# Nineteen identity products, paced by the steps of slot 1's first layer norm, in front of its transposes

### What is the reference?

```python
x = _ln(text + stage1, g1, b1)                   # (x - mean) * rsqrt(var + EPS) * g1 + b1
qc = (x @ wq.T).reshape(Bt, H, Lt, KD)
kc = (images @ wk.T).reshape(Bi, H, Li, KD)
vc = (images @ wv.T).reshape(Bi, H, Li, KD)
attc = _attention(qc, kc, vc, causal=False)
```

### Which lines change?

In front of the transposes of slot 1's step xT of stage C, TensorE gets nineteen matmuls of the 128 x 128 identity with itself. They write the bank that the transposes overwrite next, and nobody reads them. Six start when VectorE has emptied the bank of the output product, five when the moments are ready, eight when the reciprocal deviation is ready. The wait for the scaled X, and the transposes, follow as before. Nothing else changes.

```diff
+            def idle_products(out, n):
+
+                for _ in range(n):
+                    pe.matmul(out[:, 0:P], ID[:, :], ID[:, :], start=True, stop=True)
+
...
                         else:
+                            if blk == "C" and s == 1:
+                                spare = bank_a(s, a)
+                                after_d(s, by_d("OUT", "S", 0, s))
+                                idle_products(spare, 6)
+                                pe.wait_ge(moments[s], LN_NO["S"])
+                                idle_products(spare, 5)
+                                pe.wait_ge(rstd_ready[s], 3 + LN_NO["S"])
+                                idle_products(spare, 8)
                             pe.wait_ge(x_ready[s], {"C": 2, "F": 3, "3": 4}[blk])
```

### What does the profiler show before the change?

One profiled execution on the slowest core, in us unless ns is written; L12 is line 12 of the kernel. 1 busy time (PEld: TensorE's weight loads), 2 busy tenths in 40 slices (PEclk: granted clock), 3 DMA queues, 4 the chain that ended last, 5 costly groups with the idle time before them and its releaser, 6 DMA issues.

```text
span 302.6 us, 4380 instructions; the slowest of 8 cores (294.0 to 302.6 us)
## 1 busy us (share of the span) xinstructions
PE 261.4 (86%) x1632; PEld 185.2 (61%) x1632; DVE 172.7 (57%) x351; ACT 143.3 (47%) x304; POOL 46.1 (15%) x83
## 2 busy tenths in 40 slices
PE   0879998798997979989682699999999998999993
PEld 0744566576653534547562445587898887878682
DVE  4086973478731459866715349762372378989114
ACT  4935796553223365776520336754302503577500
POOL 4330000120001203000102100010050012554402
PEclk9979999999999999999977759999999999999999
DMA  7799200011054576793013170000000000000001
GB/s 138 209 332 323 108 2 0 0 36 33 0 99 40 126 95 63 71 252 159 0 37 35 35 173 0 2 0 2 0 0 3 0 2 0 0 3 2 17 0 52
DMA packets 47598, 18.53 MB, mean 61 GB/s; under 512 B 41754, under 2 KB 45786, under 8 KB 46298
## 3 DMA queue, kind: packets, MB, share of 16 engines
q1 hardware_dynamic: 46858, 17.21, 24.7%
q10 hardware_dynamic: 720, 1.06, 1.4%
HBM read 15.15 MB, written 3.11 MB: 60 GB/s over the span
## 4 chain that ended last, share of the span: by engine, by line
PE 59%; DVE 18%; ACT 9%; DMA 7%; issue 2%; POOL 2%; SPq 1%; POOLq 0%; DVEq 0%; ACTq 0%
PE PA L890 15%; PE PD L890 14%; PE PA L1068 8%; DVE NM L753 4%; PE PD L1044 3%; DVE PB L757 3%; PE PD L1038 3%; PE PA L1076 3%; DMA scratch<-WIDE 2%; PE PD L1030 2%; PE PD L1057 2%; PE PA L1098 2%; DVE X L846 2%; PE PA L928 2%; DMA OT<-scratch 2%
## 5 line engine op out<-in xcount | busy, mean ns | idle before, releaser
L753 DVE TENSOR_REDUCE NM<-PD 128x4 f32<-128x480 f32 (+2 forms) x72 | 44.6, 661 | 42.8 <-PE PD L1038 13.6
L644 ACT ACTIVATE PB<-PB 128x480 f32<-128x480 f32 (+1 forms) x68 | 38.9, 609 | 15.6 <-DVE PB L757 15.6
L1068 PE MATMUL PA<-ID,PB 128*120 128x128 f32 (+1 forms) x272 | 40.7, 288 | 3.0 <-ACT PB L644 1.9
L1068 PEld LDWEIGHTS PA<-ID,PB 128*120 128x120 f32 (+1 forms) x272 | 30.9, 143 | 18.5 <-ACT PB L644 9.1
L757 DVE TENSOR_TENSOR PB<-PD,NM 128x480 f32<-128x480 f32 (+1 forms) x68 | 42.0, 658 | 0.0
L661 ACT ACTIVATE PT<-PA 120x512 f32<-120x512 f32 (+1 forms) x56 | 31.4, 598 | 14.9 <-PE PA L1068 14.8
L890 PE MATMUL PA<-XT,W 128*128 128x256 f32 x144 | 34.5, 390 | 0.1
L890 PEld LDWEIGHTS PA<-XT,W 128*128 128x128 f32 x144 | 27.0, 195 | 5.6 <-issue 1.8
L890 PE MATMUL PD<-W,WIDE 128*128 128x256 f32 x128 | 28.8, 382 | 0.0
L890 PEld LDWEIGHTS PD<-W,WIDE 128*128 128x128 f32 x128 | 24.0, 190 | 3.8 <-issue 0.4
L890 PE MATMUL PA<-W,XT 128*128 128x256 f32 (+1 forms) x64 | 22.0, 492 | 1.0 <-ACT XT L580 0.9
(11 more groups left out here) (147 smaller groups left out, 394.5 us busy)
## 6 DMA issues: line engine op xcount, KB each, us to landing
W<-wall SPq DMA_DIRECT2D x9, 1024.0 KB, 12.9
scratch<-WIDE SPq DMA_DIRECT2D x8, 256.0 KB, 3.8
W<-wall ACTq DMA_DIRECT2D x4, 256.0 KB, 8.3
ROW<-rows SPq DMA_DIRECT2D x1, 1024.0 KB, 16.6
X<-x SPq DMA_DIRECT2D x2, 256.0 KB, 8.0
OT<-scratch SPq DMA_DIRECT2D x4, 128.0 KB, 4.2
XN<-scratch SPq DMA_DIRECT2D x4, 128.0 KB, 5.3
VS<-scratch SPq DMA_DIRECT2D x4, 128.0 KB, 5.0
```

What stands on the lines that cost most here:

```text
L644: act.activation(p, p, ACT.Exp).then_inc(exp_done[s], 1)
L753: done = own_later(dve.tensor_reduce(NM[s][:, (2 * i + e) % RING, 0:nh], tiles[e], AX.X, ALU.max, negate=True))
L1068: ins = pe.transpose(b[0:n, j * P:(j + 1) * P], probs(s, blk, i)[:, j * n:(j + 1) * n], ID[:, :])
```

### How fast was the old version?

| what | value |
|---|---|
| time, median of 3 | 302.37 us (301.09 to 305.68) |
| profiled execution: own time, span of its slowest core | 304.29 us, 302.6 us (core 1) |
| spans of the 8 cores | 296.8, 302.6, 301.2, 294.0, 295.1, 297.1, 296.4, 299.0 us |
| their mean granted TensorE clocks | 0.981, 0.960, 0.960, 0.987, 0.980, 0.981, 0.980, 0.975 |
| granted clock from 173 to 177 us | core 0 1.00, core 1 0.50, core 2 0.50, core 3 1.00, core 7 0.73 |
| busy on core 1 | PE 261.4 us (86%), DVE 172.7 us (57%), ACT 143.3 us (47%), POOL 46.1 us (15%) |

### What happened to the run time?

The edit saved 0.83% of the run time.

| what | before | after |
|---|---|---|
| time, median of 20 runs each | 303.69 us | 301.29 us |
| ratio after/before | | 0.9917, 95% interval 0.9888 to 0.9946 |
| profiled execution, its own time | 304.29 us | 299.92 us |
| span of its slowest core | 302.6 us | 297.8 us |
| mean span of its 8 cores | 297.8 us | 296.3 us |

The kernel is faster by 0.8%. The ratio leaves out slow runs, in which some cores ran at a lower clock (three of the changed kernel, 304.54, 304.75 and 327.00 us); the medians are over all twenty. Of the two profiled executions the slowest cores differ by 4.8 us, but that of before (core 1) had two more stretches at the low clock than cores 0 and 3, so the causes are read over all eight cores.

What follows compares the result with a forecast made beforehand. Slot 1's layer norm was taken to bound the kernel where the change acts. A held clock gave minus 2.2 us, or 300.2; one chance in four of another 2 to 4 us moved it to 299.8 us, range 296.5 to 302.8.

Steps and rivals of the forecast that it cites:

- The products cost nothing on the path: Layer norm's pause: nineteen products take some 3.1 us, end at 163.1 (164.0 at half clock); transposes start at 164.54 either way.
- the fill was thin: Strongest opposite case: products end 1.4 us before the transposes, clock falls later, over stage C's scores; time 303.5 us.
- pacing: Layer norm's pause: the last eight products are released at 161.82, when the reciprocal deviation is there, and end at 163.1.
- About 2.2 us: Behind slot 1's layer norm: full clock for four transposes, six small transposes and eight query products saves about 2.2 us.
- the term for the six small transposes: Between slot 1's four transposes and query products: saving taken at the same clock ratio, within about 2.2 us in all.
- One chance in four: Slowest core around 174 us: the earlier start also spares it the 0.50 clock, another 2 to 4 us; one in four.

### Why was the prediction right?

It said 299.8 us, in a range from 296.5 to 302.8, from a median of 302.37: minus 2.6 us. Measured were 303.69 us before and 301.29 after, minus 2.4 us. That the two differences lie so close is in part luck: 0.4 us of the forecast stood for a second gain that did not come, and the interval of the ratio allows 1.6 to 3.4 us.

**The main cause of the gain: the clock no longer falls in the layer norm's pause.** Before, TensorE stood idle for 5.70 us there, and in all eight cores the transposes, query transposes and query products behind it ran wholly or for the most part at the low level, 1.2 GHz. With the nineteen products the granted clock was 1.00 from the products through the first scores in all eight; the eight query products took 1.96 us in place of 3.19, and the first scores of the next stage came 8.99 us after VectorE's addition at the start of the layer norm, in place of 11.00. The stage, from that addition to slot 0's output product of stage C being added, took 37.30 us in the mean over the cores in place of 39.35. The experiments bear this out: with six of the nineteen the clock fell in seven of eight cores and the kernel took as long as before (ratio 1.002); with nineteen that load the same weights but stream 8 columns instead of 128 it fell in all eight and the kernel was 0.5% slower than before.

**"The products cost nothing on the path": right, with a mis-sized term.** They were priced by transposes of the same size at 0.16 us each, 3.1 us for nineteen, with an end 1.4 us ahead of the transposes. They took 0.236 us each, as each float32 product is two matmul instructions and a transpose one: 4.48 us, ending 0.35 us ahead. The margin was a quarter of what was predicted. The miss had a good side, and that was luck: the prediction feared that the fill was thin and the clock fell a little later, and there was no gap in the fill at all. Whether nineteen products of the price assumed had held the clock is not shown.

**The waits between the six, the five and the eight were taken as pacing; they are not.** The prediction had the last eight wait for the reciprocal deviation. In the trace the 38 instructions follow each other without a break: the deviation was ready 2.9 us after VectorE's addition, and the first eleven products ended only at about 3.4 us, an estimate from 0.236 us each. And with both inner waits removed they took 4.48 us again, with the same 0.34 us behind them. The waits did nothing here; the number of products did. With the last eight products alone, behind 3.12 us of pause, the clock fell in six cores but was back before the query products, and the stage's mean was 37.95 us against 37.30 with all nineteen.

**"About 2.2 us": 2.0.** The sum took its prices from core 1, and the term for the six small transposes was a little too large. Beside the 1.65 us of the four transposes and the eight query products it leaves about 0.55 us for them; in core 1 that stretch went from 1.25 to 0.95 us, 0.30 less, and the low clock had cost this core 1.95 us in all (first scores at 10.94 us before, 8.99 after). Over the eight cores, 10.65 to 11.37 us before, the first scores moved by 2.01 us and the whole stage by 2.05. That the gain carries to the end was right: the rest of the kernel took 102.68 us before and 102.64 after.

**"One chance in four" that the next fall of the clock goes too: it did not.** It met 5 of 8 cores before and 5 of 8 after, so 0.7 to 1.9 us in those cores stayed on the table. It is not an echo of the first fall but belongs to TensorE's next pause, 2.55 us between slot 0's first and second scores: ten more identity products there, on top of the nineteen, removed it in all eight cores, brought the stage to 36.28 us in each and the kernel to 1.35% under before. With those ten alone the fall in the layer norm's pause stayed in all eight cores; in seven of them the stage took 38.2 us in the mean, 1.9 us more than with both fills.

In the layer norm's pause idle TensorE went to 0.50, and filled TensorE stayed at 1.00. The Trainium skill, "TensorE: Matmul & The Clock Gate", Part 1, says that "the default state is throttled, and activity releases the throttle"; these rows agree with it. The profile's busy share did not tell the cases apart: with streams of 8 columns TensorE stood as busy for 2.00 of 2.00 us, and the clock was at 0.52 and then 0.50.

The kernel with the ten products alone gained as much time as the change (ratios 0.9923 and 0.9917), but by another way: the fall in the layer norm's pause was in all eight of its cores, the one behind the next pause in none, and its slowest core gained 2.4 us where the mean core gained 1.4. What stays open is why one of its cores waited 2.25 us for a transfer, and why, of cores with the same idle times, some lose the clock behind the 2.55 us pause and some don't.

### What carries over to other kernels?

Where TensorE waits for a chain of small operations of other engines and the rows behind the wait run at the low clock, full-width products that nobody reads can hold the clock at no cost, if they end before the wait does; price them by a plain product at full clock (here 0.236 us for 128 x 128 float32), not by a transpose. Look at the clock of every core, not only of the slowest, and count in how many cores each fall occurs: a cause that is there in 8 of 8 is worth its full price, one that is there in 5 of 8 shows up as spread. The fill in one pause did nothing for the next here (5 of 8 cores before and after); each of the two pauses needed its own.

### What did the runs show of the hardware?

- With 38 weight loads of 128 x 128 and streams of 8 columns, busy without a break, the clock fell to 0.50 in 8 of 8 cores; with the same loads and streams of 128 columns in 0 of 8.
- Cores with the same order of instructions and idle times within 0.02 us of each other lose the clock at different moments. With six products and then 3.25 us of pause, core 1 was at 0.50 for the transposes (1.11 us), four others only behind them, and core 7 never. Behind the 2.55 us pause 5 of 8 cores lost the clock, before and after the change; with ten products in it, none.
- A float32 product of 128 x 128 took 0.236 us at full clock, in two matmul instructions, in a row of nineteen (4.48 us; the weight loads beside them were busy for 4.32), and 0.25 in a row of eight or ten (2.02 and 2.50 us). Four transposes, one instruction each, took 0.66 us.
